# The serial stages of a sparse-attention and ternary-FFN layer made one program, with seven-product fp32 projections

## The diff under test

The whole kernel is rewritten as one block without joint ends.

- Q, K and V: tokens go in two passes of 1024, outputs in units of 256 features. A unit is a 2x2 block product, computed as seven products of quarter size instead of eight (sums of blocks of x made once for a pass, sums of weight blocks by GpSimd for each of 24 groups, results added by VectorE from PSUM). A product is four fp32 matmuls of 128x128 by 512 columns. The output projection is done in the same way, eight rounds of 256 tokens.
- The weights come from the host already transposed, so that no weight is transposed on the chip.
- Attention of a unit (four steps of 256 tokens by 4 heads) stands between the matmuls of the next V group. The mask is added by a bf16 matmul into PSUM; the softmax weights of a step are scaled by GpSimd and transposed 128 queries at a time.
- The 96 FFN weight tiles are read twice during the 24 groups, eight tiles to a group: ScalarE sums absolute values, later VectorE scales and rounds and one Sign of ScalarE writes fp8.
- FFN: the activations never leave SBUF. For each tile of 128 tokens, the activations are stationary and the fp8 weights are the 512 columns, all weights resident; h is kept in SBUF and rounded in VectorE by two operations, transposed in bf16, and the down projection of the tile before runs between the gate and up matmuls. Scales are one value for each partition.

Cut to its core (seven-product order, attention steps, ternary weights, output projection, FFN):

```diff
...
+A11, A12, A22, S1, S2, S3, S4 = range(7)
+ORDER = (("X", A11, "B11"), ("Y", S2, "T2"), ("X", A12, "B21"), ("Z", S1, "T1"),
+         ("W", S3, "T3"), ("Z", S4, "B22"), ("W", A22, "T4"))
+BANK = {"X": 0, "Y": 1, "Z": 2, "W": 3}
+TIX = {"T1": 0, "T2": 1, "T3": 2, "T4": 3}
+
+WSLOT = {"B11": A11, "B21": A12, "B22": S1, "T1": S3, "T2": S4, "T4": A22, "T3": S2}
...
-            PTBANKS = (6, 7, 0, 1)
-
...
-                        for wbase, key, done in ((WQ, "q", pe_q), (WK, "k", pe_k)):
-                            for m in range(8):
-                                bank = m % 4
-                                if key == "k" and m < 4:
-                                    if bank % 2:
-                                        t.wait_ge(ev_a, AE(tb, ("q", bank)))
-                                    else:
-                                        t.wait_ge(ev_v, VE(tb, ("q", bank)))
-                                bcol = (m // 4) * 256
-                                for c in range(8):
-                                    mi = t.matmul(
-                                        pb[bank][:, bcol:bcol + 256],
-                                        afA[:, wbase + c * 1024 + m * 128:
-                                            wbase + c * 1024 + (m + 1) * 128],
-                                        afA[:, XNT + c * 256:XNT + (c + 1) * 256],
-                                        start=(c == 0), stop=(c == 7))
...
+                def prod_mm(g, s, kc):
+                    kind, u = "VQK"[g % 3], g // 3
+                    bank, a_slot, b_name = ORDER[s]
+                    wt_ = wb[g % 2]
+                    if b_name in TIX:
+                        off = 2048 + TIX[b_name] * 512 + kc * 128
+                    else:
+                        kh, fh = int(b_name[1]) - 1, int(b_name[2]) - 1
+                        off = (kh * 4 + kc) * 256 + fh * 128
+                    first = kc == 0 and s in (0, 1, 3, 4)
+                    last = kc == 3 and s in (1, 2, 5, 6)
+                    mi = t.matmul(pb[BANK[bank]][:, 0:512], wt_[:, off:off + 128],
+                                  xw[:, a_slot * 2048 + kc * 512:
+                                     a_slot * 2048 + (kc + 1) * 512],
+                                  start=first, stop=last or kc == 3,
+                                  skip_group_check=True)
+                    if kc == 3:
+                        mi.then_inc(pP, 1)
+
...
+                def scores(q):
+                    u, p = q // 4, q % 4
+                    if p == 0:
+                        gk = 3 * u + 2
+                        t.wait_ge(ev_a, 2 * (gk + 1))
+                        t.wait_ge(ev_d, 5 * (gk + 1))
+                        t.wait_ge(kg_d, u + 1)
+                        t.wait_ge(vp_d, 4 * u + 4)
+                        t.wait_ge(vp_a, 4 * u + 4)
+                    if q:
+                        t.wait_ge(sub_d, q)
+                    mask = mask0 if u < 4 and p == 0 else maskn
+                    for par in range(2):
+                        t.matmul(pb[4 + par][:, 0:320], eyeb, mask, start=True,
+                                 stop=False, skip_group_check=True)
+                    for sub in range(2):
+                        for ci in range(2):
+                            for b in range(2):
+                                for par in range(2):
+                                    blkn = (2 * p + sub) * 2 + b
+                                    col = (sub * 2 + ci) * 80
+                                    mi = t.matmul(
+                                        pb[4 + par][b * 64:b * 64 + 64, col:col + 80],
+                                        qt[par * 64:par * 64 + 64,
+                                           ci * 1024 + blkn * 64:
+                                           ci * 1024 + blkn * 64 + 64],
+                                        kt[par * 64:par * 64 + 64,
+                                           ci * 1280 + blkn * 80:
+                                           ci * 1280 + blkn * 80 + 80],
+                                        start=False, stop=True,
+                                        skip_group_check=True)
...
+                def p_transposes(q, sub):
+                    t.wait_ge(nm_g, q + 1)
+                    if 2 * q + sub:
+                        t.wait_ge(pt_a, 2 * q + sub)
+                    for par in range(2):
+                        for ci in range(2):
+                            col = par * 320 + (sub * 2 + ci) * 80
+                            mi = t.transpose(
+                                pb[6][0:80, (par * 2 + ci) * 128:
+                                      (par * 2 + ci + 1) * 128],
+                                sb[q % 3][:, col:col + 80], eye)
+                    mi.then_inc(pTr, 1)
+
+                def values(q):
+                    u, p = q // 4, q % 4
+                    if p == 0:
+                        t.wait_ge(vg_ld, 16 * (u + 1))
+                    t.wait_ge(pt_a, 2 * q + 2)
+                    if q:
+                        t.wait_ge(ct_a, q)
+                    for sub in range(2):
+                        for ci in range(2):
+                            for b in range(2):
+                                for par in range(2):
+                                    slot = (2 * p + sub) * 2 + b
+                                    col = ci * 256 + sub * 128 + b * 64
+                                    mi = t.matmul(
+                                        pb[7][par * 64:par * 64 + 64, col:col + 64],
+                                        vp[0:80, slot * 256 + ci * 128 + par * 64:
+                                           slot * 256 + ci * 128 + par * 64 + 64],
+                                        pts[q % 2][sub][
+                                            0:80, (par * 2 + ci) * 128 + b * 64:
+                                            (par * 2 + ci) * 128 + b * 64 + 64],
+                                        start=True, stop=True,
+                                        skip_group_check=True)
+                    mi.then_inc(pPV, 1)
+
...
+                        att = kind == "V" and u >= 1
+                        q0 = 4 * (u - 1)
+                        prod_waits(g, s)
+                        prod_mm(g, s, 0)
+                        if att and 2 <= s <= 5:
+                            p_transposes(q0 + s - 2, 0)
+                        prod_mm(g, s, 1)
+                        if att and s < 4:
+                            scores(q0 + s)
+                        if att and s >= 3:
+                            values(q0 + s - 3)
+                        if kind == "Q" and 1 <= s <= 4:
+                            v_transposes(u, s - 1)
+                        prod_mm(g, s, 2)
+                        if att and 2 <= s <= 5:
+                            p_transposes(q0 + s - 2, 1)
...
+                def gate_up(c, n, wt_, bank, done):
+                    for kc in range(8):
+                        mi = t.matmul(pb[bank][:, 0:512],
+                                      aqt[:, kc * 2048 + c * 128:
+                                          kc * 2048 + (c + 1) * 128],
+                                      wt_[n][:, kc * 512:(kc + 1) * 512],
+                                      start=(kc == 0), stop=(kc == 7))
+                    mi.then_inc(done, 1)
+
...
+                def down(c, k):
+
+                    j = 8 * c + k
+                    t.wait_ge(ht_a, j + 1)
+                    if k == 0:
+                        if c:
+                            t.wait_ge(yo_d, 2 * c)
+                        else:
+                            t.wait_ge(aq_a, 16)
+                    if c == 0 and k % 2 == 0:
+                        t.wait_ge(fd_ld[k // 2], 16)
+                    for q in range(4):
+                        kc = 4 * k + q
+                        for half in range(2):
+                            mi = t.matmul(
+                                pb[4 + half][:, 0:512],
+                                hqt[j % 3][:, q * 128:(q + 1) * 128],
+                                wd[kc // 8][:, (kc % 8) * 1024 + half * 512:
+                                            (kc % 8) * 1024 + (half + 1) * 512],
+                                start=(kc == 0), stop=(kc == 31),
+                                skip_group_check=True)
+                    mi.then_inc(pFd, 1)
+
+                for c in range(17):
+                    for n in range(8):
+                        j = 8 * c + n
+                        if c < 16:
+                            if j >= 2:
+                                t.wait_ge(si_a, j - 1)
+                            else:
+                                t.wait_ge(o_d, 6 * NP)
+                            if n == 0:
+                                t.wait_ge(aq_a, c + 1)
+                            if c == 0:
+                                t.wait_ge(fg_ld[n], 32)
+                            gate_up(c, n, wg, n % 2, pFg)
```

(192 more changed lines are left out.)

2385 lines of the change are left out of this document (1176 added, 1209 removed).

## The computation

```python
def _layernorm(x, axis=-1, eps=1e-5):
    m = jnp.mean(x, axis=axis, keepdims=True)
    v = jnp.var(x, axis=axis, keepdims=True)
    return (x - m) / jnp.sqrt(v + eps)

def attn(hidden_states, Wq, Wk, Wv, Wo):      # H, D = 16, 64; BLOCK = 64; NGLOB = 16
    q = (hidden_states @ Wq.T).reshape(b, s, H, D).transpose(0, 2, 1, 3)
    k = (hidden_states @ Wk.T).reshape(b, s, H, D).transpose(0, 2, 1, 3)
    v = (hidden_states @ Wv.T).reshape(b, s, H, D).transpose(0, 2, 1, 3)
    scores = jnp.einsum('bhqd,bhkd->bhqk', q, k) * SCALE
    scores = scores + _sparse_mask(s)         # same block of 64, or a global token; causal
    attn = jax.nn.softmax(scores.astype(jnp.float32), axis=-1).astype(q.dtype)
    out = jnp.einsum('bhqk,bhkd->bhqd', attn, v)
    out = out.transpose(0, 2, 1, 3).reshape(b, s, H * D)
    return out @ Wo.T

def _weight_quant(w):                         # ternary
    scale = 1.0 / jnp.clip(jnp.mean(jnp.abs(w)), 1e-05)
    return jnp.clip(jnp.round(w * scale), -1.0, 1.0) / scale
def _act_quant(x):                            # 8 bits, a scale for each token
    scale = 127.0 / jnp.clip(jnp.max(jnp.abs(x), axis=-1, keepdims=True), 1e-05)
    return jnp.clip(jnp.round(x * scale), -128.0, 127.0) / scale
def _bitlinear(x, w):
    return jnp.einsum('bsi,oi->bso', _act_quant(x), _weight_quant(w))

x = x + attn(_layernorm(x), Wq, Wk, Wv, Wo)   # x [4, 4096, 1024], fp32
n = _layernorm(x)
x = x + _bitlinear(silu(_bitlinear(n, w_gate)) * _bitlinear(n, w_up), w_down)   # INNER = 4096
```

## Where the time went without the edit

| | |
|---|---|
| time, median of 3 runs | 3893.32 us (3892.17 to 4046.52) |
| the profiled execution | 3885.16 us |
| its span, slowest core | 3883.6 us (cores 3854.3 to 3883.6) |
| mean granted TensorE clock, by core | 0.759 to 0.765 |
| busy: PE, DVE, ACT, POOL | 2442.9, 1644.2, 712.0, 872.0 us |
| attention stage with projections, about | 140 to 1800 us |
| output projection and ternary weights, about | 1800 to 2600 us |
| gate and up, about | 2600 to 3200 us |
| down, about | 3220 to 3883 us |
| DMA | 305.08 MB, mean 79 GB/s |

### One profiled run, no edit

How to read it: one execution, slowest core, us unless ns; L and a number is a source line. 1 busy time by engine, 2 the same in 40 slices (tenths; PEclk the granted TensorE clock), 3 DMA queues, 4 the chain that set the end, 5 groups by cost and what they waited for, 6 DMA issues and landing times. The chain is left out here.

```text
span 3883.6 us, 30594 instructions; the slowest of 8 cores (3854.3 to 3883.6 us)
## 1 busy us (share of the span) xinstructions
PE 2442.9 (63%) x9799; PEld 1365.8 (35%) x9862; DVE 1644.2 (42%) x1894; ACT 712.0 (18%) x944; POOL 872.0 (22%) x627
## 2 busy tenths in 40 slices
PE   5795959596977868693333333325985983644545
PEld 4545545464645554543111111102432431222222
DVE  2123140505041423214121112123994994977977
ACT  1001010101010100001333333321110111322322
POOL 0000000000000000000333343321331332755854
PEclk8886959596968778695666666656997995877878
DMA  4002020202011020203444444445115116222232
GB/s 138 25 11 76 11 76 0 87 1 77 10 49 39 17 71 1 76 0 120 145 141 145 153 151 140 136 109 116 74 74 122 73 69 122 74 87 90 71 90 76
DMA packets 226499, 305.08 MB, mean 79 GB/s; under 512 B 128691, under 2 KB 145236, under 8 KB 226340
## 3 DMA queue, kind: packets, MB, share of 16 engines
q10 hardware_dynamic: 144640, 130.04, 12.1%
q1 hardware_dynamic: 70246, 135.05, 11.2%
q0 software_dynamic: 11456, 38.04, 2.8%
HBM read 185.36 MB, written 88.10 MB: 70 GB/s over the span
## 5 line engine op out<-in xcount | busy, mean ns | idle before, releaser
L747 PE MATMUL pb<-afB 128*128 128x512 f32 x512 | 259.6, 671 | 464.1 <-DMA afB<-ctx_scr 464.1
L1020 PE MATMUL pb<-abF 128*128 128x512 bf16 x2007 | 446.5, 382 | 60.8 <-DMA abF<-tu_scr 56.4
L406 PE MATMUL pb<-afA 128*128 128x256 f32 x2048 | 462.6, 391 | 8.0 <-ACT afA L595 8.0
L424 PE MATMUL pb<-afA 128*64 128x512 f32 x1024 | 441.2, 593 | 0.0
L1307 PE MATMUL pb<-abG 128*128 128x512 bf16 x1002 | 294.1, 446 | 227.2 <-DVE abG L1259 225.0
L406 PEld LDWEIGHTS pb<-afA 128*128 128x128 f32 x2048 | 402.4, 197 | 68.3 <-issue 11.0
L641 POOL DMA_DIRECT2D ctx_scr<-afA x16 | 13.2, 826 | 1646.1 <-ACT afA L621 1646.1
L747 PEld LDWEIGHTS pb<-afB 128*128 128x128 f32 x512 | 109.5, 218 | 613.8 <-issue 613.8
L1020 PEld LDWEIGHTS pb<-abF 128*128 128x128 bf16 x2048 | 200.4, 98 | 308.0 <-issue 73.1
L1105 POOL TENSOR_TENSOR afF<-afF 128x512 f32<-128x512 f32 x128 | 182.2, 1423 | 408.5 <-ACT afF L986 408.5
L1307 PEld LDWEIGHTS pb<-abG 128*128 128x128 bf16 x1024 | 103.9, 109 | 418.2 <-issue 351.7
(11 more groups left out here) (146 smaller groups left out, 2669.6 us busy)
## 6 DMA issues: line engine op xcount, KB each, us to landing
h_scr<-afF SPq DMA_DIRECT2D x128, 256.0 KB, 2.4
afG<-h_scr SPq DMA_DIRECT2D x128, 256.0 KB, 3.0
afW<-wg ACTq DMA_DIRECT2D x48, 512.0 KB, 4.3
afW<-wu ACTq DMA_DIRECT2D x48, 512.0 KB, 4.1
afW<-wd ACTq DMA_DIRECT2D x48, 512.0 KB, 4.6
afA<-x SPq DMA_DIRECT2D x16, 512.0 KB, 3.3
ctx_scr<-afA POOLq DMA_DIRECT2D x16, 512.0 KB, 5.5
afW<-wg SPq DMA_DIRECT2D x16, 512.0 KB, 4.9
```

Source lines behind the costliest of these rows:

```text
L406: mi = t.matmul(pb[bank][:, bcol:bcol + 256], afA[:, wbase + c * 1024 + m * 128: wbase + c * 1024 + (m + 1) * 128], afA[:, XNT + c * 256:X ...
L424: mi = t.matmul(pb[bki][0:64, 0:512], afA[:, XNT + c * 256 + tg * 64: XNT + c * 256 + tg * 64 + 64], afA[:, WV + c * 1024 + n * 512: WV + ...
L747: m = t.matmul(pb[4 + n][:, 0:512], afB[:, CTXF + p * 1024 + c * 128: CTXF + p * 1024 + (c + 1) * 128], afB[:, WO + c * 1024 + n * 512: WO ...
L1020: m = t.matmul(pb[b][:, 0:512], abF[:, base + c * 2048 + kc * 128: base + c * 2048 + (kc + 1) * 128], abF[:, ATL + c * 2048 + tb2 * 512: A ...
```

## Timing with the edit

Faster: a run takes 54.4% less time than it did.

The changed kernel takes 1773.78 us (median of 10 runs, 1764.24 to 1799.41), the kernel before 3893.28: a ratio of 0.4555, 95% interval 0.454 to 0.457. The prediction was 1995 us with a range from 1890 to 2140.

What follows compares the result with a forecast made beforehand. TensorE was taken as the bound, in one almost unbroken stream at full clock: its terms summed to 1860 to 1930 us, and start, FFN step, last tile and short waits brought about 2000; predicted 1995 us, range 1890 to 2140.

Steps and rivals of the forecast that it cites:

- TensorE's stream: Whole kernel: one almost unbroken stream of TensorE work, 1860 to 1930 us, with ternary work under the projections and VectorE hidden.
- The fp32 and bf16 unit costs: Projections and FFN: a 512-column fp32 matmul takes 0.862 us, a bf16 one 0.222 us, fp8 columns at the bf16 rate.
- the term for attention: Attention: 512 scores, 512 values and 256 transposes, 181 + 113 + 58 = 352 us, perhaps 280.
- an allowance for the drains that are gone: Attention: perhaps 280 us in place of 352, since the drains between heads are gone.
- up to the first product: Start of the kernel: about 35 us outside the TensorE stream before the first product.
- projections and attention: Q, K, V groups with attention: 937 to 1030 us put together, of which Q, K and V matmuls 579 us.
- output projection with the last attention steps: Output projection stage: 228 to 237 us put together, of which 224 output matmuls take 193 us.
- FFN with its step in and its tail: FFN stage: 757 us put together, with 3072 matmuls 682 us and 512 bf16 transposes about 40 us.
- only at the full clock: Whole kernel: the forecast needs 2.4 GHz, which a fuller TensorE stream should keep; 1.00 granted where PE is busy.
- each bf16 transpose: FFN: 512 bf16 transposes, about 40 us in all.
- the step in and the tail: Outside the TensorE stream: 15 us at the step into the FFN and 20 us for the last tile.
- Waits in the attention slots: Attention slots: 30 to 60 us of short waits outside the TensorE stream.

## Review

### Why the prediction was wrong

**What was right.** The forecast said that TensorE's stream would set the end, with the ternary work and VectorE hidden under it, and so it came. PE is busy 1698 of 1781 us and idle 83; in the FFN it is busy 695 of 711 us with the clock at 1.00. The fp32 and bf16 unit costs carried over: the output projection was put at 193 us and took 200 of busy time, the matmuls with fp8 columns run at the rate of bf16 ones: a step of the FFN, 24 matmuls and four transposes, takes 5.40 us, 0.216 a matmul.

```profile
1300.44 1.89 PE L759 MATMUL pb<-wg,aqt 128*128 128x512 fp8e4 x8
...
1305.84 1.89 PE L759 MATMUL pb<-wg,aqt 128*128 128x512 fp8e4 x8
```

**The step that failed** is the term for attention. It took the busy time of a score (0.353 us), a value (0.221) and a transpose from rows of the kernel before, multiplied, and came to 352 us, or 280 with an allowance for the drains that are gone. Measured are 27.3 + 38.5 + 40.8 = 106.6 us. That is 173 us under the lower figure and 245 under the upper, and the whole miss of 221 lies between them. By stages (prediction's terms put together, then measured): up to the first product 35, 46.9 us; projections and attention 937 to 1030, 796.6; output projection with the last attention steps 228 to 237, 226.4; FFN with its step in and its tail 757, 711.1.

**Why it was so cheap.** Three things stood in those rows that were gone in the changed kernel: a lower clock, drains, and an order of matmuls without overlap.

*The clock.* The prediction holds "only at the full clock", yet its unit costs for attention were measured at half of it: three quarters of the scores and all values and transposes of the kernel before were granted 0.50. It took the clock to be low (0.65, the row that it names shows 0.66) where PE is mostly idle; the values of the kernel before had 0.50 with PE busy 7.06 of 7.06 us. At 1.00 a score of the kernel before takes 0.24 us of busy time (3.86 us for 16), and where the changed kernel was made to wait ahead of them, values took 1.97 us a step at 0.50 against 1.15 at 1.00, transposes 1.05 against 0.60. By these figures the term of 352 us comes to some 210 to 220 at the full clock (123 for the scores, 86 to 99 for values and transposes). That is an estimate; no run changes the clock alone.

*Drains and order.* The price of one score matmul of 64x64 by 80 columns, all at a granted clock of 1.00:

| | same quarter in a row | neighbours in different quarters |
|---|---|---|
| a drain for each pair | 0.28 us (kernel before; 0.45 at clock 0.50) | 0.22 us (drains put into the changed kernel) |
| no drain for a pair | 0.11 us (reordered by quarter), 0.15 us (kernel before with two drains) | 0.05 us (changed kernel) |

The kernel before has a drain ahead of each head; its heads alternate between two halves of the rows and write the same bank. The changed kernel gives each half a bank of its own and has no drain. And its neighbouring matmuls stand in different quarters of the array, and overlap. With drains alone put back the changed kernel took 1881 us, and the scores took 89 us more of PE's time, busy or idle ahead of them; with the order alone changed it took 1823 us, and values and scores took 55 more, 23 of them in the values. The Trainium skill (TensorEngine Tiling (Array Packing), Key Properties) says that different tiles of the array can execute weight loads and matmuls in parallel; the 0.11 against 0.05 us agrees. Put back together, the drains and the order of the values would make the 106.6 us some 219 (again an estimate), about what is left of the 352 at the full clock. So of the 245 us too many, some 130 to 140 are the clock and the rest drains and order. The forecast took a fifth off for the drains, and had the clock of its own rows and the overlap not at all.

**Smaller terms.** The FFN was put 46 us too high. The bf16 unit was 446.5 us divided by the 2007 matmuls that the trace recorded, of 2048 (0.222 us; a matmul of the changed kernel takes 0.216): 19 us. For each bf16 transpose 0.08 us was taken, where four take 0.22 us of the stream: 12 us. And 35 us were put aside for the step in and the tail, where PE idles 16.5 us in the whole stage. Waits in the attention slots were put at 30 to 60 us; PE idles 24 us in all during the projections. Its longest waits are these (us in total, times, longest). The first, of the transposes of x, lies ahead of the first product, the second in the projections, the third at the last attention steps, in the output projection:

```profile
PE pb L438 <- DVE xin L845: 24.2, 3, 21.1
PE pb L455 <- ACT e L1262: 10.8, 3, 6.2
PE pb L511 <- DVE kt L897: 9.7, 1, 9.7
```

Against this, the projections were slower on the slowest core than at full clock, 669 us of busy time for the products where core 0, at a mean clock of 0.991, has 621. So the miss would have been some 50 us larger had the assumed full clock held. Core 1 and core 2 in the same stretch of the same execution (PE, PEld, DVE, ACT, POOL, clock, DMA share, GB/s):

```profile
core 1: us, PE busy (x) PEld busy (x) DVE busy (x) ACT busy (x) POOL busy (x), PEclk, DMA share, GB/s
60.00:200.00 140.00, 140.00 (x673) 66.28 (x672) 35.75 (x65) 62.25 (x114) 31.83 (x31) 1.00 0.72 191
core 2: us, PE busy (x) PEld busy (x) DVE busy (x) ACT busy (x) POOL busy (x), PEclk, DMA share, GB/s
60.00:200.00 140.00, 140.00 (x594) 64.07 (x593) 30.75 (x55) 50.00 (x92) 26.31 (x26) 0.81 0.58 146
```

The prediction assumed the full clock wherever PE is busy. PE is busy for all 140 us on both cores, and one is granted 1.00, the other 0.81. Core 3 has 0.81 again from 540 to 680 us. It ends at 1781.0 us, core 0, with a mean clock of 0.991, at 1719.7.

**The main cause of the measured outcome.** The kernel went from 3893 to 1774 us because TensorE no longer waits and has less to do: in the profiles its idle time falls by 1358 us (1440.7 to 82.7) and its busy time by 745 (2442.9 to 1698.3). The longest waits of the kernel before were these: the output projection for context read back from DRAM, the transposes of x at the start of a round for VectorE, and the down projection for VectorE's rounding. The same matmuls wait 0, 34 and 8.5 us in the changed kernel.

```profile
PE pb L747 <- DMA afB<-ctx_scr: 464.1, 16, 31.5
PE pb L385 <- DVE afA L524: 248.1, 8, 36.8
PE pb L1307 <- DVE abG L1259: 225.0, 93, 13.7
```

Part of the busy time is the clock and not less work: summed over the records of the traces, PE was busy 662 us at a granted clock of 0.50 before and 22 us after. At the full clock those 662 us would be about half, an estimate.

Shown by undoing one part each in the changed kernel: softmax of a step waited for in place of filled with projection matmuls, 276 us more; 88 of 96 ternary tiles behind the projections in place of under them, 173 us more, with 196 us more of idle PE; a drain at each score pair, 108 us more; scores and values without overlap between quarters, 49 us more. An eighth product for each group took 87 us of PE busy time and, with a higher clock on that run's slowest core, 32 us of time. Read from the traces alone, and not undone by a run: the FFN, 1283 us in two stages before and 711 after, of which the down stage kept PE busy 338 of 663 us behind VectorE's 511 us; and the V projection, 512 matmuls on a stationary of 64 tokens, 441 us, now 224 matmuls of the same columns, 193 us by the same unit, an estimate. What weights transposed ahead of time save was not tried by itself.

The order of these parts matters. In the kernel before, taking most of the drains out saved 80 us of PE and 0.75% of the time, because VectorE's softmax chain became the wait (5.7 to 72.2 us). In the changed kernel, where TensorE is the bound, 89 us of drains came out in full: 108 us more of time, 103 between the two profiles.

### What to carry to other kernels

Before a unit cost is taken from a row, read the granted clock of the stretch in which its instructions stand, not that of the fullest stretch. Then ask what stands around a small matmul: a drain, or a neighbour in the same part of the array. Here clock, drain and order together were nine tenths of a score's 0.45 us. Before a cheaper matmul is counted as time, look at which engine's wait ends last in its stage; in a stream without gaps it counts in full, behind another engine's chain hardly at all. Work with long chains over several engines (softmax, rounding of weights) belongs in slots between matmuls that are there anyway.
